# Twelve-layer perceiver block on eight cores: bf16 maxima, doubled latents, unread matmuls, and weighted sums moved directly behind the scores

## The diff under test

In layer 0's loop the weighted sums of b-1 move from the end of the pass to directly behind the scores of b+1; the key products of b+2 follow, and the transposed maxima of b and their broadcast are put inside the key products, ahead of the second and of the fourth (last) group. The maxima are kept in bf16 and moved by one-pass matmuls against a bf16 identity. The zeroed and masked padding latents become a second copy of the latents, so the extra matmul that masked them is gone. The floors of the key sums are written beside the sums, and one reduction takes the larger. The last element's subtraction, exponential and weighted sums are cut in two parts. In set-up, one memset is dropped, transfers are reordered and one conversion on GpSimd is put later. In the later layers unread matmuls are added between the dependent steps and at the ends of the layers, and three of five state-space products move from layer 5 to the beginning of layer 6 on GpSimd, one to layer 9.

```diff
@@ layer 0, TensorE @@
         for b in range(B):
...
                 for j in range(NGS):
                     scores(b + 1, j)
...
-            max_T(b)
-            if b + 2 < B:
-                keys(b + 2)
-            if b == B - 2:
-                values(0)
-            max_bcast(b)
             if b >= 1:
                 weighted(b - 1)
+            if b + 2 < B:
+                keys(b + 2, {1: lambda: max_T(b), 3: lambda: max_bcast(b)})
+            else:
+                max_T(b)
+                if b == B - 2:
+                    values(0)
+                max_bcast(b)
...
-            t.transpose(misc[:, 0:KP], mxp, g.ident[0:KP, 0:KP]).then_inc(f["s_maxT"].sem, 1)
+            t.matmul(misc[:, 0:KP], mxp, g.ident_bf[0:KP, 0:KP], start=True, stop=True).then_inc(f["s_maxT"].sem, 1)
...
-            t.matmul(misc[0:KP, P:2 * P], mq.to_broadcast([P, KP]), g.ident, start=True, stop=True).then_inc(f["s_mb"].sem, 1)
+            t.matmul(misc[0:KP, P:2 * P], mq.to_broadcast([P, KP]), g.ident_bf, start=True, stop=True).then_inc(f["s_mb"].sem, 1)
...
-                    t.matmul(o, latT[:, b, :], wlat[:, b, :], start=True, stop=False)
-                    m = t.matmul(o, padrow, g.ones[0:1, :], start=False, stop=True)
+                    m = t.matmul(o, latT[:, b, :], wlat[:, b, :], start=True, stop=True)
...
@@ layer 0, VectorE @@
-            ln(v.tensor_reduce(ksum, ksq[b % 2].rearrange("p c (h d) -> p c h d", h=2)[:, :, :, 0:32], AX.X, ALU.add))
-            v.tensor_tensor(ksum, ksum, floor[b % 3][:, :, None].to_broadcast([KP, NCH + 1, 2]), ALU.max).then_inc(f["k_sum"].sem, 1)
+            ln(v.tensor_reduce(sf[b % 3][:, :, :, 0], ksq[b % 2].rearrange("p c (h d) -> p c h d", h=2)[:, :, :, 0:32], AX.X, ALU.add))
+            v.tensor_reduce(ksum, sf[b % 3], AX.X, ALU.max).then_inc(f["k_sum"].sem, 1)
...
-        v.tensor_tensor(t, t, mrow[:, None, :].to_broadcast([KP, NCH + 1, P]), ALU.subtract).then_inc(f["s_last"].sem, 1)
+        for part in LAST:
+            n = part.stop - part.start
+            v.tensor_tensor(t[:, part, :], t[:, part, :], mrow[:, None, :].to_broadcast([KP, n, P]), ALU.subtract).then_inc(f["s_last"].sem, 1)
...
@@ layer 0, set-up @@
-        p.memset(latT, 0.0).then_inc(f["l0_lat_zero"].sem, 1)
-        e.wait_ge(f["l0_lat_zero"].sem, f["l0_lat_zero"](1))
...
+        a.activation(latT[:, :, S:], latT[:, :, 0:S], ACT.Copy).then_inc(f["l0_lat2"].sem, 1)
...
         own_context()
         key_fold(0)
+        own_low()
         scaled(0)
...
@@ cross attention (layers 3 and 6) @@
-    m = [tmp.take(UB) for _ in range(2)]
+    m = [tmp.take(UB, BF16) for _ in range(2)]
...
+        if layer == 6:
+            e.wait_ge(ln1["ready"].sem, ln1["ready"](1))
+            g.s4["pool_products"](e, range(1, 4))
...
         weighted(NG - 1)
+        fill(g, 2, 1)
         values(NBLK - 1)
+        fill(g, 4, 1)
         output(NBLK - 1)
+        fill(g, 9, 1)
...
@@ layer 4, TensorE @@
+        fill(g, 6, 2)
         pe_T(e, f["b_P0"], 0)
+        fill(g, 4, 2)
         pe_T(e, f["b_P1"], 1)
+        fill(g, 2, 2)
...
-        fill(g, 4, 0)
+        fill(g, 9, 0)
...
@@ layer 5, GpSimd @@
-        g.s4["pool_products"](e, range(0, 5))
+        g.s4["pool_products"](e, range(0, 1))
...
@@ layers 7 and 10, TensorE @@
         ln1["pe"](e)
+        fill(g, 1, 6)
...
+        fill(g, 2, 6)
...
+        fill(g, 8, 6)
...
+        fill(g, 2, 5)
...
+        fill(g, 3, 5)
...
+        fill(g, 1, 5)
...
+        fill(g, 15 if soft else 9, 5)
...
@@ layer 8, TensorE @@
+        fill(g, 1, 5)
...
+        fill(g, 10, 5)
...
@@ layer 9, TensorE and GpSimd @@
+        fill(g, 1, 6)
...
+        fill(g, 1, 6)
...
+        fill(g, 4, 6)
...
-        fill(g, 6, 0)
+        fill(g, 14, 0)
...
-        g.s4["pool_products"](e, range(5, 8))
+        g.s4["pool_products"](e, range(4, 8))
```

More of the change, by code:

```diff
@@ L347, in layer_l0_cross @@
     stats, mv = late.take(6 * NCH)[0:KP], late.take(2 * NCH)[0:KP]
-    floor = [late.take(NCH + 1)[0:KP] for _ in range(3)]
+    sf = [late.take(4 * (NCH + 1)).rearrange("p (c h two) -> p c h two", h=2, two=2)[0:KP] for _ in range(3)]
     lnfloor = late.take(1)
@@ L354, in layer_l0_cross @@
     kinv = [late.take(2 * (NCH + 1)).rearrange("p (c h) -> p c h", h=2)[0:KP] for _ in range(2)]
-    mxp, mq = late.take(P)[0:KP], late.take(1)
+    mxp, mq = late.take(P, BF16)[0:KP], late.take(1, BF16)
     mrow = late.take(P)[0:KP]
@@ L358, in layer_l0_cross @@
     zsel, zlat = late.take(S), late.take(CW)
-    padrow = late.take(KP)[0:1]
     maskf = tmp.take(KEYS)[0:B]
@@ L382, in layer_l0_cross @@
     PARTS = ((0, 4, 0, 1), (4, 6, 0, 1), (6, B, 3, 5))
+    LAST = (slice(0, 7), slice(7, NCH + 1))
     def row_stats(e, b):
@@ L424, in sp @@
         load_rows(e, 0)
+        e.wait_ge(setup["x_in"].sem, setup["x_in"](16))
         load_T(e, 0)
+        e.wait_ge(rows_in[0].sem, 16)
+        load_rows(e, 1)
         e.dma_start(g.w["l0x"][:, first:], g.a["l0x"][:, first:]).then_inc(f["l0_w_late"].sem, 16)
-        load_rows(e, 1)
         load_rows(e, 2)
@@ L463, in pool @@
         ln(p.memset(wall[DC:DC + 2, :, :], 1.0))
-        ln(p.memset(padrow, MASKED))
         for i in range(3):
-            ln(p.memset(floor[i][:, LAT:LAT + 1], 64.0e-16))
+            ln(p.memset(sf[i][:, LAT, :, 1], 64.0e-16))
         ln(p.memset(lnfloor, LN_FLOOR))
-        p.memset(padrow[:, 0:S], 0.0).then_inc(f["l0_zero"].sem, 1)
+        p.tensor_copy(g.ident_bf, g.ident).then_inc(f["l0_zero"].sem, 1)
         e.wait_ge(f["l0_zero"].sem, f["l0_zero"](1))
@@ L514, in own_context, with own_low @@
             ln(p.tensor_copy(g.cT_hi[0:DC, :], ctxT[0][0:DC, :]))
+        def own_low():
             p.tensor_tensor(g.cT_lo, ctxT[0][0:DC, :], g.cT_hi[0:DC, :], ALU.subtract).then_inc(f["l0_own"].sem, 1)
@@ L526, in pool @@
             shift(b)
-        e.wait_ge(f["s_last"].sem, f["s_last"](1))
+        e.wait_ge(f["s_last"].sem, f["s_last"](2))
         g.ffn_prep["pool"](e)
@@ L554, in dve @@
         e.wait_ge(f["l0_zero"].sem, f["l0_zero"](1))
-        variances(1)
+        row_stats(e, 1)
         e.wait_ge(f["q_ss"].sem, f["q_ss"](1))
         v.tensor_scalar(qinv, g.ps[:, 3, :], 64.0e-16, None, ALU.max).then_inc(f["q_max"].sem, 1)
-        row_stats(e, 2)
+        row_variances(e, 1)
         e.wait_ge(f["q_inv"].sem, f["q_inv"](1))
         v.scalar_tensor_tensor(out=qn, in0=g.ps[:, 2, :], scalar=qfac, in1=qinv, op0=ALU.mult, op1=ALU.mult).then_inc(f["q_ready"].sem, 1)
-        row_variances(e, 2)
+        variances(2)
         e.wait_ge(f["l0_F"].sem, f["l0_F"](1))
@@ L567, in dve @@
         i.then_inc(f["l0_F_dve"].sem, 1)
-        row_stats(e, 3)
         key_sums(0)
-        row_variances(e, 3)
         def scores(b, j):
@@ L599, in dve @@
             key_max(b)
+            if b == 0:
+                variances(3)
             if b + 1 < B:
@@ L662, in deviations @@
             ln(a.activation(lnv, mv.rearrange("p (c two) -> p c two", two=2)[:, :, 1], ACT.Ln, bias=g.eps5[0:KP, :]))
-            a.activation(floor[b % 3][:, 0:NCH], lnv, ACT.Exp, bias=lnfloor[0:KP, :])
+            a.activation(sf[b % 3][:, 0:NCH, :, 1], lnv[:, :, None].to_broadcast([KP, NCH, 2]), ACT.Exp, bias=lnfloor[0:KP, :])
             a.activation(std, lnv, ACT.Exp, scale=0.5)
@@ L697, in probs @@
         def probs(b):
-            done = (f["s_shift"].sem, f["s_shift"](b + 1)) if b < B - 1 else (f["s_last"].sem, f["s_last"](1))
-            e.wait_ge(*done)
-            a.activation(s[b % 3], s[b % 3], ACT.Exp).then_inc(f["s_p"].sem, 1)
+            if b < B - 1:
+                e.wait_ge(f["s_shift"].sem, f["s_shift"](b + 1))
+                a.activation(s[b % 3], s[b % 3], ACT.Exp).then_inc(f["s_p"].sem, 1)
+                return
+            for i, part in enumerate(LAST):
+                e.wait_ge(f["s_last"].sem, f["s_last"](i + 1))
+                a.activation(s[b % 3][:, part, :], s[b % 3][:, part, :], ACT.Exp).then_inc(f["s_p"].sem, 1)
         def sums_out(b):
@@ L708, in act @@
         deviations_T(0)
-        e.wait_ge(f["l0_mask"].sem, f["l0_mask"](1))
-        load_mask(e, 0)
         e.wait_ge(f["q_mm"].sem, f["q_mm"](1))
@@ L718, in act @@
         a.activation(qinv, qsq, ACT.Exp, scale=-0.5).then_inc(f["q_inv"].sem, 1)
+        e.wait_ge(f["l0_mask"].sem, f["l0_mask"](1))
+        load_mask(e, 0)
+        deviations(1)
         for i in range(NKS):
@@ L763, in pe @@
         e.wait_ge(first_norm["rows"].sem, first_norm["rows"](1))
-        fill_early(2)
+        fill_early(1)
         first_norm["pe"](e)
@@ L784, in deviations_T, with keys @@
             t.transpose(misc[0:NCH, 256:256 + KP], std, g.ident[0:KP, 0:KP]).then_inc(f["c_stdT"].sem, 1)
-        def keys(b, between=None):
+        def keys(b, between):
             e.wait_ge(T_in[b % 3].sem, 16 * (b // 3 + 1))
@@ L791, in keys @@
                 k = NKS * b + i
-                if i == 2 and between is not None:
-                    between(1)
```

(17 more changed lines are left out.)

8 lines of the change are left out of this document (3 added, 5 removed).

## The program it belongs to

```python
q = rmsnorm(layernorm(latents) @ Wq.T)                  # two heads of 64
k, v = rmsnorm(layernorm(context) @ Wk.T), layernorm(context) @ Wv.T
k, v = concat(k, rmsnorm(ln_latents @ Wlk.T)), concat(v, ln_latents @ Wlv.T)
latents += softmax(mask(q @ k.T * scale)) @ v @ Wo.T + bo
```

## The kernel as it stood

| | |
|---|---|
| measured time, 2 runs | 457.42 and 485.68 us, median 471.55 us |
| profiled execution, its own time | 457.31 us, span of the slowest core 455.5 us |
| spans of the cores | 451.3 to 455.5 us, granted clock 0.910 to 0.924 |
| busy: PE, PEld, DVE, ACT, POOL | 384.8, 279.8, 291.4, 193.3, 222.9 us |
| chain that ended last | PE 53%, DVE 27%, ACT 8%, issue 4%, DMA 3%, POOL 3% |
| fills (L244), 277 of 128x512 bf16 | 72.5 us, mean 396 ns |

### Profiler output for the unedited kernel

How to read it: one execution, slowest core, us unless ns; L and a number is a source line. 1 busy time by engine, 2 the same in 40 slices (tenths; PEclk the granted TensorE clock), 3 DMA queues, 4 the chain that set the end, 5 groups by cost and what they waited for, 6 DMA issues and landing times.

```text
span 455.5 us, 7506 instructions; the slowest of 8 cores (451.3 to 455.5 us)
## 1 busy us (share of the span) xinstructions
PE 384.8 (84%) x2813; PEld 279.8 (61%) x2813; DVE 291.4 (64%) x733; ACT 193.3 (42%) x397; POOL 222.9 (49%) x247
## 2 busy tenths in 40 slices
PE   3888999999889897999988799999965357998567
PEld 1567999997744533588867365688854123674334
DVE  3889979889768875755342524756245489936454
ACT  3634444543438653465541433566623341114521
POOL 6956578788580040144339999643422159302000
PEclk9999599999999998999995899999985566999769
DMA  7729647000000001998000000000012000450000
GB/s 183 237 61 262 199 138 266 3 3 1 0 1 0 1 1 46 345 342 315 2 1 1 1 1 0 1 1 1 1 55 95 1 0 0 140 230 1 0 2 3
DMA packets 5797, 33.57 MB, mean 74 GB/s; under 512 B 1233, under 2 KB 2050, under 8 KB 4994
## 3 DMA queue, kind: packets, MB, share of 16 engines
q1 hardware_dynamic: 4992, 32.97, 22.3%
q10 hardware_dynamic: 770, 0.13, 0.2%
HBM read 32.96 MB, written 0.03 MB: 72 GB/s over the span
## 4 chain that ended last, share of the span: by engine, by line
PE 53%; DVE 27%; ACT 8%; issue 4%; DMA 3%; POOL 3%; ACTq 1%; DVEq 0%; POOLq 0%
PE banks L864 4%; PE banks L799 3%; DVE room L2593 3%; PE banks L838 3%; DVE room L2588 3%; PE banks L244 3%; PE banks L1610 3%; PE banks L1626 2%; PE banks L1630 2%; PE banks L1627 2%; PE banks L1611 2%; PE banks L1612 2%; DMA room<-in_mask_tok 2%; PE banks L1589 2%; PE banks L1894 2%
## 5 line engine op out<-in xcount | busy, mean ns | idle before, releaser
L244 PE MATMUL banks<-ctx_hi 128*128 128x512 bf16 x277 | 72.5, 396 | 9.5 <-DVE room L2593 9.0
L1428 POOL TENSOR_TENSOR room<-room 128x768 bf16<-128x768 f32 (+1 forms) x24 | 40.7, 1695 | 68.5 <-ACT room L1467 40.1
L244 PEld LDWEIGHTS banks<-ctx_hi 128*128 128x128 bf16 x277 | 27.7, 106 | 37.9 <-issue 13.2
L1490 DVE TENSOR_REDUCE room<-banks 128x1 f32<-128x512 f32 x64 | 34.8, 584 | 22.6 <-PE banks L1589 22.1
L1466 ACT ACTIVATE room<-banks 128x768 bf16<-128x768 f32 (+1 forms) x32 | 27.7, 865 | 27.9 <-PE banks L1612 26.5
L505 POOL TENSOR_TENSOR room<-room 128x1792 f32<-128x1792 f32 x7 | 23.5, 3359 | 17.4 <-ACT room L695 17.4
L799 PEld LDWEIGHTS banks<-room 97*128 97x128 f32 x208 | 27.3, 210 | 3.4 <-ACT room L681 2.8
L799 PE MATMUL banks<-room 97*128 97x128 f32 x208 | 28.2, 296 | 1.2 <-ACT room L681 1.0
L1610 PE MATMUL banks<-room,ctxT_hi 97*128 97x256 bf16 x104 | 28.5, 274 | 0.0
L1611 PE MATMUL banks<-room,ctxT_hi 96*128 96x256 bf16 x104 | 28.4, 273 | 0.0
L1612 PE MATMUL banks<-room,ctxT_lo 96*128 96x256 bf16 x104 | 28.1, 270 | 0.0
(11 more groups left out here) (582 smaller groups left out, 936.1 us busy)
## 6 DMA issues: line engine op xcount, KB each, us to landing
room<-in_moe SPq DMA_DIRECT2D x1, 6144.0 KB, 30.0
room<-in_ctx_rows SPq DMA_DIRECT2D x9, 637.0 KB, 6.2
room<-in_ctx_T SPq DMA_DIRECT2D x8, 624.0 KB, 5.9
room<-in_moe SPq DMA_DIRECT2D x1, 4100.0 KB, 14.3
room<-in_l1s SPq DMA_DIRECT2D x1, 2048.0 KB, 10.1
room<-in_l1x SPq DMA_DIRECT2D x1, 1920.0 KB, 11.1
room<-in_l2x SPq DMA_DIRECT2D x1, 1920.0 KB, 34.0
room<-in_moe_b SPq DMA_DIRECT2D x1, 1024.0 KB, 6.3
```

Source lines behind the costliest of these rows:

```text
L244: g.nc.tensor.matmul(g.ps[:, bank, :], rows[:, 0:P], rows[:, 0:BANK], start=True, stop=True)
L1428: eng.tensor_tensor(pl[k % 3][:, 0:n, :], pf[k % 2][:, 0:n, :], ph[k % 3][:, 0:n, :], ALU.subtract).then_inc(sem, 1)
L1490: v.tensor_reduce(pm[:, u // 4, u % 4:u % 4 + 1], unit_bank(b, u)[:, 0:n], AX.X, ALU.max).then_inc(f["x_red"].sem, 1)
```

## On the chip

Slower: a run takes 6.5% more time than it did.

The changed kernel takes 487.34 us (median of 11 runs, 485.02 to 488.83) against 458.72 us before (median of 10 runs); the ratio is 1.0645, 95% interval 1.0613 to 1.0677. Some executions of a kernel fall into a slower state of the chip (four of these ten of the kernel before, single ones in the experiments), and the ratios compare the others only. By the ratio it is slower by 6.5%, some 30 us. The forecast of no change (456 us, 445 to 468 us) was wrong.

What follows compares the result with a forecast made beforehand. The prediction took full TensorE to bound layer 0's loop and the clock to matter on the chain behind it. From 457.3 us, plus 12 for the loop, less 2 set-up and 11 later layers: 456 us, range 445 to 468 us.

Steps and rivals of the forecast that it cites:

- the loop's term: Layer 0's loop: TensorE waits about 2.5 us per pass for subtraction and exponential; a pass grows from 10.9 to 13.1 us.
- the size of the loop's loss: Layer 0's loop: five or six longer passes and the tail cost about 12 us, split last element's 1.5 us counted in.
- the moved GpSimd products fit in idle time: Later layers: state-space products moved on GpSimd fit in its idle time; no cost was put in the sum.
- The gain of the later layers: Behind layer 0: unread matmuls hold the clock, 12 us back in layers 4, 7 and 9 to 11, less about 1 us.
- The saving of 2 us in set-up: Set-up ahead of layer 0's loop: the shorter set-up repays about 2 us.
- upper alternative, 467 us: Whole kernel: fills fail to raise the clock, loop loses in full; about 467 us, 2% slower; over 2% slower had 0.25.

## Looking back

### Why the prediction was wrong

**The main cause.** The changed kernel is some 30 us slower because of the new order of TensorE's work in layer 0's loop: the weighted sums of an element now come directly behind the next scores, and the transposed maxima of the next element behind them. What a maximum sets off on the other engines is no longer ready when TensorE comes to it, neither the probabilities nor the statistics of a later element's rows (their deviations), which VectorE takes behind the maxima. With only this order put back the changed kernel took 459.2 us (ratio 1.0039 to the kernel before, and 1.0645 with it); with only this order put into the kernel before it took 489.6 us (ratio 1.0719).

**The direction of the loop's term was right.** The prediction said that the new order takes away the slack between the broadcast of a maximum and the weighted sums that need its subtraction and exponential, and that a pass grows from 10.9 to 13.1 us. With the order alone, passes of core 0 took 13.5 us at a granted clock of 1.00, with 6.9 us from the broadcast to the end of the exponential where 6.0 us were forecast. That size held at the full clock. The place of the wait was only in part foreseen: in the second to fourth pass TensorE stood for 2.0 us ahead of the transposed row deviations of a later element, a second chain that the prediction does not have. With the order alone both chains were equally long, to 0.05 us.

**The step that failed first was the size of the loop's loss: 12 us forecast; layer 0 came 24.4 us later on core 0, and 30.6 us in the mean of the eight cores (24.4 to 35.7 us).** Three terms were missed.

1. *The tail cost 10 to 13 us.* Of the forecast's 12 us, which already count 1.5 us won by cutting the last element's work in two, five passes at 2.2 us leave some 2.5 us for it. In the last two passes there are no key products to fill in. In the new order the maxima of the last element stand behind the weighted sums of the one before, and these wait for their own probabilities. Two waits that had overlapped follow one another: the last two broadcasts are 12.2 us apart instead of 6.3 us, and the tail of core 0 takes 36.4 us instead of 26.5 us. With the old order back in these two passes alone the kernel took 475.2 us, 12 us less.
2. *The clock, not forecast at all in the loop.* On core 0 the granted clock was 1.00 in the third to fifth pass before, and 0.79 to 0.89 after. The 26 scores of a pass took up to 5.92 us instead of 3.17 us, and the 26 weighted sums up to 5.60 us (core 5) instead of 3.02 us. In the Trainium skill, "TensorE: Matmul & The Clock Gate", section "What's actually happening", the gate's ratio is set by how busy TensorE has been recently; the trace agrees in so far as slow products stand behind waits, as scores of 4.80 us behind one of 2.02 us. But not every wait had this price: with the order alone, the same wait of 1.95 us was followed by scores at the full clock on core 0 and by scores of 5.92 us on core 5. In the fifth pass of the changed kernel the low clock is worth 1.65 us (15.48 us on core 0, 13.83 us on core 2, with equal waits). How much of the 30 us is clock in all was not separated by a run. Unread matmuls ahead of the weighted sums gave no gain (489.8 us): in three of the five full passes the wait stands elsewhere, and they stood in front of ready work. The cores lie 10.3 us apart after and 4.2 us before, and the slowest counts.
3. *The subtraction on GpSimd, taken from the rows of before at 3.36 us, took 4.00 us.* The edits moved the row of maxima that it reads by 62 words. With two words of padding it took 3.36 us again and the kernel 483.1 us, 4.3 us less. On core 0 it counts only where TensorE waits for the exponential: there the waits got 0.65 us shorter, while the passes that wait for the deviations stayed at 14.43 us.

**The second step that failed was "the moved GpSimd products fit in idle time".** That looked at GpSimd's idle time only. In layer 9 a fourth state-space product on GpSimd delays the large sum that follows until it starts together with a small VectorE scaling on TensorE's path; the scaling took 4.57 us instead of 0.84 us, TensorE stood for 4.3 to 4.7 us, and on seven cores its clock fell to 0.51 to 0.54 for the following 15 us. The section from the queries to keys to the last picked products took 49.3 us instead of 40.35 us: 8.9 us lost. On the eighth core, where the clock came back early, it took 42.7 us: the wait is the smaller part, the clock behind it the larger. With the products put back the section took 38.7 us and the kernel 480.0 us; the stretch from layer 0 to layer 9 then took 2.7 us more, which is what moving them had won. The Trainium skill, "GPSIMD Engine Reference", section "Specifications", says that GpSimd shares its SBUF interfaces with VectorE, with contention for VectorE instructions in a 2-port mode or with two SBUF inputs. The trace shows the lengthening and its end with GpSimd's first step of the sum (402.58 and 402.53 us on core 0), and does not show the mode.

**The gain of the later layers was about as forecast.** Forecast were 11 us net from the higher clock behind layer 0, by unread matmuls between the steps; measured on core 0 were 0.2 us ahead of layer 3, 1.4 us in layer 3, 3.7 us in layer 4, 4.1 us in layers 6 to 8 and the start of 9, and 1.5 us at the end, together 10.8 us. The granted clock in layer 4 and in layers 7 to 9 went from 0.50 to 1.00, and the products of layer 4 from 7.09 to 3.79 us. Not all of it is the unread matmuls': the 2.7 us of the moved products are in it. On the other side these matmuls help inside layer 9's selection too, where the section with the products put back took 1.6 us less than before. No run had the unread matmuls alone.

**The saving of 2 us in set-up is not seen.** The first broadcast of core 0 starts at 40.06 us and not at 41.75 us, but over the eight cores it moved by 1.9 us earlier to 1.4 us later, 0.4 us earlier in the mean. With the old order put back, where the broadcast stands at the same place in the work, it came 0.7 us later in the mean than in the kernel before.

**The sum on core 0** is then: 24.4 us in layer 0 (1.7 us of set-up won, 16.1 us lost in the passes, 10.0 us in the tail), less 9.3 us up to layer 9, plus 8.9 us there, less 1.5 us behind it, 22.5 us in all as measured (478.0 against 455.5 us); the slowest core has 7 us more, all of it in layer 0. The forecast had 12 us less 2 and 11 us. Its upper alternative, 467 us, let only the gains fail and left out that the loop's own loss could be twice as large. That the gains came as forecast did not help: they only paid for layer 9.

### What to carry to other kernels

In a software pipeline, the distance from the instruction that starts a chain through other engines to the one that consumes it is worth as much as the chain is long; before moving a consumer forward, add up every chain whose distance the move changes (here one through the exponential and one through the row statistics) and compare each with the work left between, in the full passes and again in the last ones, where filling work is gone and two such waits can fall one behind the other. A wait on TensorE costs more than itself, because the work behind it can run at half clock; and work moved on an engine off the path must be checked for what it will overlap with, not only for idle time.

### What the runs showed of the hardware

- GpSimd's subtraction of a broadcast row from 128x1792 f32 values took 3,359 ns before, 3,997 ns after with unchanged shape, and 3,356 ns with two words of padding ahead of the row. The place of one operand in SBUF was worth 19%. Which address rule is behind it stays open; one padding was tried. The Trainium skill, "GPSIMD Engine Reference", section "3.1 Elementwise — side-by-side cycle accounting", gives about 2.6 cycles per element for this kind of instruction; as an estimate by that page, 1792 elements at 1.2 GHz are 3.9 us, near the slower of the two measured times and not the faster.
- A VectorE scaling of 128x64 values took 0.25 us alone, 4.58 us when it began together with a GpSimd sum step of 128x2048 values (4.56 us), and 0.84 us when it began 0.79 us before the end of such a step. In all these cases, and in that of a VectorE product of 128x64 values that took 3.90 us beside a GpSimd subtraction of 4.09 us and 0.23 us otherwise, the VectorE instruction ended 0.05 to 0.09 us behind the GpSimd one. Other VectorE instructions ran beside the same sum step at their usual time: the search for the eight largest of 128x1664 values took 1.88 us there (median of all 1.89 us).
- The same wait can be followed by either clock. In layer 9 all eight cores of the changed kernel waited 4.3 to 4.7 us at the same instruction; seven then had a granted clock of 0.51 to 0.54 over 15 us and one had 0.89, and that one was 6.6 us faster through the section.
